# Cross-attention's key and value projections moved into the self-attention stage of a decoder layer

### What is the reference?

```python
# self-attention, 16 heads of 32, with relative positions
q, k, v = heads(x @ Wq + bq), heads(x @ Wk + bk), heads(x @ Wv + bv)
scores = (q k^T + rel_q(q, dist_emb) + rel_k(k, dist_emb)) / sqrt(32)
ctx = softmax(scores) @ v
x = layernorm(x + post_ln(ctx @ Wo + bo + x))
# cross-attention, 16 heads of 64, causal; k and v come from ctx_1024, which is an input
q = x @ Wq + bq;  k = ctx_1024 @ Wk + bk;  v = ctx_1024 @ Wv + bv
out = softmax(mask(q k^T) / sqrt(64)) @ v @ Wo + bo
x = layernorm(x + out)
# then slot attention, 16 experts, tokens attending to slots, layernorm
```

### What does the change do?

- Self-attention projects cross-attention's k and v as well, two pairs of heads in each quad: per pair 4 matmuls of 512 columns for k and 16 of 128 columns for v, spread over the ticks by `KV_AT`. ScalarE evicts them, and they are stored to HBM. ctx_1024 is loaded once per sequence (1 MB), the weights of k and v per pair (512 KB).
- To make room, the transposed scores of self-attention have two heads' space in place of four, and its context is made in two halves; the two band windows lie packed in three PSUM banks, not four.
- Cross-attention keeps all eight weight blocks of q on chip, loads x once per sequence, and loads k and v of each pair (256 KB each). Its softmax tiles have two sets of buffers and its turns lag a whole pair; v's bias is added on ScalarE when the context is evicted.

```diff
-Q_AT, K_AT, HI_AT = [5, 6, 7, 8], [10, 11, 12, 13], [9, 14]
-V_AT, V_OUT_AT, LOAD_AT, CX_OUT_AT = {0: [0], 1: [1, 2], 2: [3]}, 2, 3, 4
+Q_AT, K_AT, HI_AT = {5: [0], 6: [1], 7: [2], 8: [3]}, {13: [0, 1], 14: [2, 3]}, [9, 15]
+V_AT, V_OUT_AT, LOAD_AT = {0: [0], 1: [1, 2], 2: [3]}, 2, 3
+HALF = NT // 2
+CX_AT, CX_OUT_AT = [HALF + LAG_A, LAG_A], [HALF + LAG_A + 1, LAG_A + 1]
+KV_AT = [[1, 2, 3, 4, 5, 6, 7, 8, 9, 10, 11, 11, 12, 13, 14, 15], list(range(NT)), list(range(NT)),
+         [0, 1, 2, 3, 4, 4, 5, 6, 7, 7, 8, 9, 10, 10, 11, 12]]
...
-        pt = sb("a_pt", [P, HQ, T4, S])
+        pt = sb("a_pt", [P, 2, T4, S])
         v = [sb(f"a_v{i}", [P, S]) for i in range(4)]
-        cx = sb("a_cx", [P, S])
         ident = sb("a_ident", [P, P])
-        ps_q = ps("a_ps_q", [P, 2, 512])
-        ps_k = ps("a_ps_k", [P, 2, 512])
+        oc = sb("a_oc", [P, K4, S])
+        okv = [sb(f"a_okv{i}", [P, 2, K4, P]) for i in range(2)]
+        kv = [sb(f"a_kv{i}", [P, S]) for i in range(2)]
+        bk = sb("a_bk", [P, XP])
+        ps_b = ps("a_ps_b", [P, 3 * 512])
+        ps_q, ps_k = ps_b[:, 128:128 + WIN], ps_b[:, 128 + WIN:128 + 2 * WIN]
+        ps_o = ps("a_ps_o", [P, 512])
         ps_s = [ps(f"a_ps_s{i}", [P, 512]) for i in range(2)]
         ps_t = ps("a_ps_t", [P, 512])
...
+            def store_kv(g, n):
+                sp.wait_ge(sem["a_kv_out"], 4 * g + n + 1)
+                settle()
+                sp.dma_start(dr[("b_k", "b_v")[n % 2]](2 * g + n // 2), kv[n % 2][:, :])\
+                    .then_inc(sem[f"a_kv_stored{n % 2}"], 16)
...
-                w = 384 - P * t
-                for kind, src, table, out in (("q", qs, eq, ps_q), ("k", ks, ek, ps_k)):
-                    free = NT * g + i
-                    if counts(free):
-                        pe.wait_ge(sem[f"a_{kind}_staged"], free)
-                    for n in range(2):
-                        mm = pe.matmul(out[:, n, 0:WIN // 2], src[j % 2][:, h, t * P:(t + 1) * P],
-                                       table[:, w + n * (WIN // 2):w + (n + 1) * (WIN // 2)], start=True, stop=True)
-                    mm.then_inc(sem[f"a_{kind}_band"], 1)
+                w, free = 384 - P * t, NT * g + i
+                rows = slice(t * P, (t + 1) * P)
+                if counts(free):
+                    pe.wait_ge(sem["a_q_staged"], free)
+                pe.matmul(ps_q[:, 0:384], qs[j % 2][:, h, rows], eq[:, w:w + 384], start=True, stop=True)
+                if counts(free):
+                    pe.wait_ge(sem["a_k_staged"], free)
+                pe.matmul(ps_q[:, 384:WIN], qs[j % 2][:, h, rows], eq[:, w + 384:w + WIN], start=True, stop=True)
+                pe.matmul(ps_k[:, 0:256], ks[j % 2][:, h, rows], ek[:, w:w + 256], start=True, stop=True)\
+                  .then_inc(sem["a_q_band"], 1)
+                pe.matmul(ps_k[:, 256:WIN], ks[j % 2][:, h, rows], ek[:, w + 256:w + WIN], start=True, stop=True)\
+                  .then_inc(sem["a_k_band"], 1)
...
-            def context(g, j):
-                pe.wait_ge(sem["a_pt_out"], NT * g + NT)
-                if inside(g + 2):
+            def context(g, j, half):
+                pe.wait_ge(sem["a_pt_out"], NT * g + HALF * (half + 1))
+                pe.wait_ge(sem["a_v_out"], g + 1)
+                if half == 0 and inside(g + 2):
+                    pe.wait_ge(sem["a_lo"], 2 * (g + 2) + 1)
+                elif half == 0:
+                    pe.wait_ge(sem["a_cx_out"], 2 * g)
+                elif inside(g + 2):
                     pe.wait_ge(sem["a_v_out"], g + 3)
-                for r in range(T4):
-                    for h in range(HQ):
-                        mm = pe.matmul(ps_c[D * h:D * (h + 1), :], v[j][:, r * P + D * h:r * P + D * (h + 1)],
-                                       pt[:, h, r, :], start=(r == 0), stop=(r == T4 - 1))
+                else:
+                    pe.wait_ge(sem["a_cx_out"], 2 * g + 1)
+                for n in range(2):
+                    for late in range(2):
+                        for hh in range(2):
+                            r, h, row = 2 * late + n, 2 * half + hh, D * (2 * late + hh)
+                            mm = pe.matmul(ps_c[row:row + D, :], v[j][:, r * P + D * h:r * P + D * (h + 1)],
+                                           pt[:, hh, r, :], start=(n == 0), stop=(n == 1))
                 mm.then_inc(sem["a_cx_ready"], 1)
+            def project_kv(g, j, m):
+                c, kind, n = m // 8, m // 4 % 2, m % 4
+                if m == 0 and j == 0:
+                    pe.wait_ge(sem["a_oc_in"], 4 * g + 16)
+                if m % 8 == 0:
+                    pe.wait_ge(sem[f"a_okv_in{c}"], 16 * g + 16)
+                if n == 0 and counts(4 * g + m // 4):
+                    pe.wait_ge(sem["a_kv_out"], 4 * g + m // 4)
+                if kind == 0:
+                    mm = pe.matmul(ps_o[:, :], okv[c][:, 0, n, :], oc[:, n, :], start=(n == 0), stop=(n == K4 - 1))
+                else:
+                    for k in range(K4):
+                        mm = pe.matmul(ps_o[:, n * P:(n + 1) * P], oc[:, k, n * P:(n + 1) * P], okv[c][:, 1, k, :],
+                                       start=(k == 0), stop=(k == K4 - 1))
+                if n == 3:
+                    mm.then_inc(sem["a_kv_ready"], 1)
...
-                    act.activation(st[h % 2][:, t, :].rearrange("p (a n) -> p a n", a=2),
-                                   src[:, :, 0:WIN // 2], ACT.Copy).then_inc(sem[f"a_{kind}_staged"], 1)
+                    act.activation(st[h % 2][:, t, :], src, ACT.Copy).then_inc(sem[f"a_{kind}_staged"], 1)
...
+            def kv_out(g, j, n):
+                act.wait_ge(sem["a_kv_ready"], 4 * g + n + 1)
+                if counts(2 * g + n // 2):
+                    act.wait_ge(sem[f"a_kv_stored{n % 2}"], 16 * (2 * g + n // 2))
+                if n % 2 == 0:
+                    act.activation(kv[n % 2][:, :], ps_o[:, :], ACT.Identity, bias=bk[:, 2 * j + n // 2:2 * j + n // 2 + 1])\
+                       .then_inc(sem["a_kv_out"], 1)
+                else:
+                    act.activation(kv[n % 2][:, :], ps_o[:, :], ACT.Copy).then_inc(sem["a_kv_out"], 1)
+                if n == 3 and j == 3 and inside(g + 1):
+                    act.dma_start(oc[:, :, :], dr["a_oc"](g + 1)).then_inc(sem["a_oc_in"], 16)
+                if n % 2 and inside(g + 1):
+                    act.dma_start(okv[n // 2][:, :, :, :].rearrange("p a k n -> p (a k n)"),
+                                  dr["b_wkv"](2 * ((j + 1) % 4) + n // 2)).then_inc(sem[f"a_okv_in{n // 2}"], 16)
...
+                if i == HALF:
+                    dve.wait_ge(sem["a_cx_ready"], 2 * g + 1)
+                dve.tensor_copy(pt[:, h % 2, :, t * P:(t + 1) * P],
                                 ps_t[:, :].rearrange("p (r n) -> p r n", r=T4)).then_inc(sem["a_pt_out"], 1)
-            def cx_out(g, j):
-                dve.wait_ge(sem["a_cx_ready"], g + 1)
-                if counts(g):
-                    dve.wait_ge(sem["a_stored"], 16 * g)
-                dve.sem_inc(sem["a_dve_waited"], 1)
-                dve.tensor_scalar(cx[:, :], ps_c[:, :], cols[:, j, 2:3], None, ALU.add).then_inc(sem["a_cx_out"], 1)
+            def cx_out(g, j, half):
+                rows, others = slice(64 * half, 64 * half + 64), slice(64 - 64 * half, 128 - 64 * half)
+                moved = v[(j + 3) % 4]
+                dve.wait_ge(sem["a_cx_ready"], 2 * g + half + 1)
+                dve.tensor_copy(moved[rows, :], ps_c[others, :]).then_inc(sem["a_cx_moved"], 1)
+                dve.wait_ge(sem["a_cx_moved"], 2 * g + half + 1)
+                dve.scalar_tensor_tensor(moved[rows, :], ps_c[rows, :], cols[rows, j, 2:3], moved[rows, :],
+                                         ALU.add, ALU.add).then_inc(sem["a_cx_out"], 1)
...
-        cT = [sb(f"b_cT{i}", [P, K4, S]) for i in range(2)]
-        w = {n: [sb(f"b_w{n}{i}", [P, K4, P]) for i in range(2)] for n in "qkv"}
-        bqk = [sb(f"b_bqk{i}", [P, 2]) for i in range(2)]
-        bv = [sb(f"b_bv{i}", [P, P]) for i in range(2)]
+        wq = sb("b_wq", [P, XP, K4, P])
+        cols = sb("b_cols", [P, XP, 2])
         qT = [sb(f"b_qT{i}", [P, S]) for i in range(2)]
         kT = [sb(f"b_kT{i}", [P, S]) for i in range(2)]
         v = [sb(f"b_v{i}", [P, T4, P]) for i in range(2)]
-        sc = [sb(f"b_sc{i}", [P, S]) for i in range(NP)]
-        mx = sb("b_mx", [P, NP])
-        sm = sb("b_sm", [P, NP])
-        inv = sb("b_inv", [P, NP])
-        pt = [sb(f"b_pt{i}", [P, 2, T4, S]) for i in range(2)]
+        sc = [[sb(f"b_sc{j}{i}", [P, S]) for i in range(NP)] for j in range(2)]
+        mx, sm, inv = ([sb(f"b_{n}{j}", [P, NP]) for j in range(2)] for n in ("mx", "sm", "inv"))
+        pt = sb("b_pt", [P, 2, T4, S])
         cx = [sb(f"b_cx{i}", [P, S]) for i in range(2)]
         mask = sb("b_mask", [P, S])
         ident = sb("b_ident", [P, P])
-        ps_p = ps("b_ps_p", [P, 2, 512])
```

(156 more changed lines are left out.)

262 lines of the change are left out of this document (118 added, 144 removed).

### Where does the old version spend its time?

How to read it: one execution, slowest core, us unless ns; L and a number is a source line. 1 busy time by engine, 2 the same in 40 slices (tenths; PEclk the granted TensorE clock), 3 DMA queues, 4 the chain that set the end, 5 groups by cost and what they waited for, 6 DMA issues and landing times. The chain is left out here.

```text
span 4272.1 us, 67667 instructions
## 1 busy us (share of the span) xinstructions
PE 3681.4 (86%) x19584; PEld 2298.4 (54%) x19584; DVE 2230.7 (52%) x6128; ACT 1678.6 (39%) x3639; POOL 1859.8 (44%) x1684
## 2 busy tenths in 40 slices
PE   6988888888888886769999999999989987788686
PEld 4766666667676674325556666655545552122244
DVE  4666676767666665773554555455523231111155
ACT  4666666666666664333333333333312110000023
POOL 3766666667676665433444444444511100000012
PEclk9999999999999998989999999999989998898798
DMA  6999999999999997455555555555355328999723
GB/s 246 399 375 391 386 385 374 386 369 386 373 388 377 385 387 295 142 176 194 180 180 175 173 172 176 179 178 180 128 183 186 107 74 350 420 421 421 290 79 118
DMA packets 544321, 1151.74 MB, mean 270 GB/s; under 512 B 34240, under 2 KB 206912, under 8 KB 494912
## 3 DMA queue, kind: packets, MB, share of 16 engines
q1 hardware_dynamic: 539520, 1141.13, 71.7%
q10 hardware_dynamic: 4032, 7.34, 0.5%
q0 software_dynamic: 512, 0.26, 0.0%
HBM read 745.46 MB, written 403.18 MB: 269 GB/s over the span
## 5 line engine op out<-in xcount | busy, mean ns | idle before, releaser
L433 POOL TENSOR_SCALAR a_sc<-a_sc,a_inv 128x512 f32<-128x512 f32 x512 | 818.5, 1602 | 383.1 <-DVE a_inv L383 313.1
L1004 POOL TENSOR_SCALAR b_sc<-b_sc,b_inv 128x128 f32<-128x128 f32 (+3 forms) x512 | 549.6, 1082 | 657.5 <-DVE b_inv L957 657.5
L284 ACT ACTIVATE a_stage_q<-a_ps_q 128x640 f32<-128x640 f32 x512 | 360.0, 703 | 469.8 <-PE a_ps_q L201 442.5
L962 DVE COPY b_pt<-b_ps_t 128x128 f32<-128x128 f32 (+3 forms) x512 | 250.2, 489 | 547.3 <-PE b_ps_t L863 547.3
L390 DVE COPY a_pt<-a_ps_t 128x512 f32<-128x512 f32 x512 | 353.6, 691 | 280.3 <-PE a_ps_t L187 242.3
L376 DVE CUSTOM_DVE_ANT_0 a_sc<-a_ps_s,a_rq 128x512 f32<-128x512 f32 x512 | 353.9, 691 | 197.2 <-PE a_ps_s L177 145.0
L918 ACT ACTIVATE b_sc<-b_sc,b_mx 128x128 f32<-128x128 f32 (+3 forms) x512 | 281.0, 550 | 446.7 <-DVE b_mx L951 446.7
L274 ACT ACTIVATE a_sc<-a_sc,a_mx 128x512 f32<-128x512 f32 x512 | 370.5, 724 | 77.5 <-DVE a_mx L376 75.9
L175 PE MATMUL a_ps_s<-a_ks,a_qs 128*128 128x512 f32 x512 | 261.2, 510 | 139.4 <-DMA a_rk<-band_k 103.9
L284 ACT ACTIVATE a_stage_k<-a_ps_k 128x640 f32<-128x640 f32 x512 | 359.1, 701 | 30.4 <-DMA band_k<-a_stage_k 30.4
L187 PEld LDWEIGHTS a_ps_t<-a_ident,a_sc 128*128 128x128 f32 x2048 | 249.9, 145 | 218.2 <-issue 201.2
(11 more groups left out here) (200 smaller groups left out, 6159.5 us busy)
## 6 DMA issues: line engine op xcount, KB each, us to landing
band_q<-a_stage_q SPq DMA_DIRECT2D x128, 1280.0 KB, 9.0
band_k<-a_stage_k SPq DMA_DIRECT2D x128, 1280.0 KB, 11.6
a_rk<-band_k SPq DMA_DIRECT2D x128, 1024.0 KB, 13.9
a_rq<-band_q SPq DMA_DIRECT2D x256, 512.0 KB, 14.6
d_w<-in_e_W SPq DMA_DIRECT2D x32, 4096.0 KB, 36.9
b_xT<-x1T SPq DMA_DIRECT2D x64, 1024.0 KB, 5.7
b_cT<-in_ctxT SPq DMA_DIRECT2D x64, 1024.0 KB, 8.4
d_wg<-in_e_Wg SPq DMA_DIRECT2D x16, 4096.0 KB, 28.0
```

Of the source, the lines that this page charges most:

```text
L284: act.activation(st[h % 2][:, t, :].rearrange("p (a n) -> p a n", a=2), src[:, :, 0:WIN // 2], ACT.Copy).then_inc(sem[f"a_{kind}_staged"], 1)
L433: pool.tensor_scalar(sc[n][:, :], sc[n][:, :], inv[:, n:n + 1], None, ALU.mult)\
L1004: pool.tensor_scalar(sc[i][:, 0:width(i)], sc[i][:, 0:width(i)], inv[:, i:i + 1], None, ALU.mult).then_inc(sem["b_normed"], 1)
```

### What were the times without the change?

| what | value |
|---|---|
| median of three runs | 4261.78 us |
| the profiled execution | 4274.03 us, span 4272.1 us |
| busy share of the span: TensorE, VectorE, ScalarE, GpSimd | 86%, 52%, 39%, 44% |
| mean granted TensorE clock | 0.942 |
| cross-attention's matmuls, first to last start | 1931.1 to 3105.5 us |
| HBM traffic | 745.46 MB read, 403.18 MB written |

### Faster or slower?

The edit saved 4.0% of the run time.

The changed kernel takes 4093.81 us (median of four runs, 4092.59 to 4095.31) against 4263.24 us for the kernel before on the same chip (four runs): a ratio of 0.960, 95% interval 0.958 to 0.962, or 169 us less.

The account below looks back on a forecast made before the run. Self-attention was taken as bound by DMA with TensorE 87% busy, cross-attention by TensorE alone. From 4262 us, plus 323 for self-attention, minus 467 for cross-attention, other stages unchanged: 4118 us, range 4030 to 4215 us.

Parts of the forecast that it names:

- self-attention's loss: Self-attention: each of 32 quads takes 10.1 us longer with the added k and v work, a cost of 323 us.
- cross-attention's gain: Cross-attention: each of 64 pairs takes 7.3 us less without making k and v, a gain of 467 us.
- self-attention takes 15.2 us of matmuls per quad and comes to 61 us: Self-attention: 15.2 us added to TensorE's 44.4 us make 59.6 us; with some waiting, 61 us per quad against 50.9.
- the 1.4 foreseen: Self-attention: about 1.4 us of TensorE waiting stay per quad, after new work fills the old 6.5 us of idle time.
- DMA would need 57 us per quad, so both limits are nearly full: Self-attention: DMA moves 19.4 MB per quad and gets 2.4 MB more; at 381 GB/s that is 57 us.
- cross-attention loses 7.6 us per pair and waits 0.3 us: 10.7 us: Cross-attention: k and v, 3.8 us each, leave the 18.0 us pair; 10.4 us of TensorE and a little waiting make 10.7.
- the 10.4 foreseen: Cross-attention: 10.4 us of TensorE work left per pair once k and v are made elsewhere.
- The other side: Both attention stages: idle time unfilled, quad 66.1 us (cost 486); softmax chain holds pair at 11.5 (gain 416); 4332 us; slower 0.06.

Follow-up runs that it names:

- the two DMA bound variants: The changed kernel with 18 of 20 new matmuls per pair left out, 4023.57 us; and with neither new matmuls, evictions nor traffic, 3846.66 us.

### Why was the prediction right in its total and off in both of its terms?

**The main cause.** The changed kernel takes 4093.8 us, 169 us less. Cross-attention's k and v matmuls left a stage in which TensorE was the only limit (busy 98%, DMA share 0.54) and went to one limited by DMA (share 0.99), where TensorE stood idle 13% of the time. From its first score tile to its last, the first stage lost 374 us, 5.9 us per pair of heads; the second grew by 215 us, 6.7 us per quad. Their difference, 159 us, and 24 us saved between the stages make the 178 us between the two profiled executions (169 us between the medians), with 4 us lost elsewhere. (Of the 24 us, about 5 lie between cross-attention's first matmul of q and its first score tile, where k and v of the first pair are no longer made; the rest wasn't tried apart.)

How the work fitted in: from the first score tile of self-attention to the last TensorE was busy 1391.7 us before and 1768.5 us after, which is 43.6 and 55.4 us per quad (four heads of one sequence). Of these 11.8 us more, 5.0 us went into time in which TensorE had been idle, and 6.7 us made the quad longer, from 50.3 to 57.0 us.

**The total** was forecast as 4118 us in a range of 4030 to 4215 us. The direction and the size held (144 us foreseen), but self-attention's loss was put 108 us too high (323 against 215) and cross-attention's gain 93 us too high (467 against 374), and the two errors cancelled. That the total came within 24 us is luck. The 24 us saved between the stages were put at nothing.

**Step: "self-attention takes 15.2 us of matmuls per quad and comes to 61 us".** The mechanism was right: idle time of TensorE is filled, and its own work becomes the limit. With the new traffic left out and the matmuls kept, a quad took 56.9 us, and with both 57.0 us. The size was wrong by 4.0 us. 3.4 of them are the matmuls' term: TensorE's busy time grew by 11.8 us, not 15.2. Another 0.8 is its old work, 44.4 us as counted in the middle of the stage against 43.6 over all of it. The idle time left, 1.7 us, was close to the 1.4 foreseen.

Two things lie between 15.2 and 11.8. The 15.2 was twice a sum of two groups' busy times, and groups of overlapping matmuls add up to more than the engine's time: by the starts of the matmuls the two projections took 7.0 us of each pair, 14.0 us for two pairs. The other 2.2 us are busy time that the old work lost, and the clock has a part in it. The kernel before waited once in each quad for over 3 us (24 times between 200 and 1400 us, 18 of them for a band), and at 23 of these waits the granted clock fell to 0.50, which is 1.2 of 2.4 GHz, and matmuls took about twice as long. Here are the end of such a wait and eight instructions of self-attention's own v projection behind it, the stretch around them (PE busy first; the clock third from the end), and eight instructions of the same projection after the change:

```profile
830.12 0.79 PE L175 MATMUL a_ps_s<-a_ks,a_qs 128*128 128x512 f32 x1 [3.63 <-DMA a_rk<-band_k]
832.63 1.91 PE L225 MATMUL a_ps_c<-a_wv,a_xT 128*128 128x128 f32 x8
```
```profile
830.00:834.00 4.00, 3.88 (x16) 3.70 (x17) 1.79 (x5) 1.66 (x3) 1.06 (x2) 0.50 1.05 432
```
```profile
825.01 1.05 PE L259 MATMUL a_ps_c<-a_wv,a_xT 128*128 128x128 f32 x8
```

Busy time times what was missing of the clock, added up us by us, is 53.5 us of that stretch before, 2.3 us per quad, and 6.4 us after, 0.3 per quad. The clock isn't the whole account: in the kernel with neither the new matmuls nor the new traffic it stood at 0.99 too, and TensorE was busy 43.3 us per quad all the same, with some 135 waits in that stretch, most of them short, against 81. What many short waits add to the busy time wasn't tried.

**Step: "DMA would need 57 us per quad, so both limits are nearly full".** With 18 of the 20 new matmuls per pair left out and all traffic kept, a quad took 54.5 us at 396 GB/s. The kernel before moved 381 GB/s, which was taken as the ceiling and was not quite it. DMA is the lesser of the two limits by 2.4 us, and its new traffic cost 0.1 us beside the matmuls: without either addition a quad took 49.1 us, with the traffic and a tenth of the matmuls 54.5, with the matmuls alone 56.9, with both 57.0. The Trainium skill, *DMA: Bandwidth & Descriptors* (Specifications), gives about 358 GB/s as the limit of HBM per core, as half of what two cores have. One core alone moved 396 here, so that half didn't bind it, and the measurement decides.

**Step: "cross-attention loses 7.6 us per pair and waits 0.3 us: 10.7 us".** It came to 12.25 us in the steady part. The start, about 18.0 us per pair, was right (18.02 by the evictions of q), though the division given for it, 64 pairs between 1931 and 3106 us, makes 18.4. By the starts of matmuls in the trace before, k took 3.44 us and v 3.58 us of a pair, 7.0 us and not 7.6: the same overcounting. Next, q's four k-steps, run two and two before, stand one by one between turns and take 4.0 us in place of 3.5. And 0.9 us of stalls came up, where 0.2 us had been: the copies that free the turns' PSUM buffers wait behind four scalings on VectorE. With these copies interleaved with the scalings, nothing else changed, the pair fell to 11.55 us and the kernel to 4063.1 us.

**The part of it that no busy share showed.** With 3 us of q's matmuls left out, a pair still took 11.5 us (and 11.0 us with VectorE's copies interleaved as well), so TensorE's work was not the only limit any more. TensorE and VectorE waited for each other by turns: VectorE stood idle 2.93 us in each pair during the context and the next first scores. With the context moved behind those scores (and q's last two steps one and two turns earlier) and no work left out, the pair fell to 10.99 us and the kernel to 4026.1 us, TensorE busy 98.6%. That leaves about 10.8 us as TensorE's own work, near the 10.4 foreseen; the 1.3 us by which the changed kernel's pair is longer than 10.99 come from the order of the programs, for no work was left out. *TensorE: Matmul & The Clock Gate* (Part 2) of the Trainium skill says that matmuls stay in program order and only weight loads are pulled ahead. The trace agrees: q's matmul, which needs nothing from VectorE, stands behind a turn that waits 0.57 us.

**The other side**, 4332 us, took the idle time of self-attention as not filled, a quad at 66.1 us, and cross-attention held by its softmax chain at 11.5 us per pair. Its first half didn't come: TensorE's waits for the bands, 68.2 us in a stretch of 1200 us, are gone from the list after. With the same traffic and the new matmuls left out they were 84.5 us; the matmuls fill the time in which the bands arrive. Its second half came and was exceeded, 12.25 us per pair, for another reason: the hand-overs above, and not the chain.

### What carries over to other kernels?

Work moved from a stage bound by TensorE to one bound by DMA cost there the larger of the two new needs (7.8 us of matmuls, 5.4 of traffic, 7.9 together), not their sum, and two runs that leave out one each show which. Price the moved matmuls by their spacing in the trace (14.0 us here), not by the sum of their groups' busy times (15.2), and expect that the host stage may lose some busy time when its waits go (11.8 net). When the fullest engine's load drops by 40%, as here, look for the next limit in the hand-overs of its in-order program (which copy stands behind what, which engine has nothing to do meanwhile), for these cost 1.3 us of 12.25 here while no engine but TensorE was over 75% busy.

### What did the runs show of the hardware?

- Granted clock in self-attention was 0.94 before, with a wait of over 3 us in each quad, and 0.99 after. Between 200 and 1400 us it stood at 1.2 GHz in 23 places before, about one per quad, and in 2 after, both beside idle times of over 6 us. It was 0.99 too in the kernel without any of the new work, though TensorE idled 11.5% of that stretch; its longest wait for a band was 1.9 us, and the clock fell in 4 places. With the traffic and a tenth of the matmuls, waits for a band of up to 5.9 us, it was 0.96, with 21 places. So these kernels don't rank by the share of idle time; those with long single waits had the lower clock. (Each of these stretches also has idle times of some 6 us with no releaser in the trace: the kernel before has six, the others two.) Which part of the rearrangement shortened the waits wasn't tried.
- One core's DMA queues moved 393 to 396 GB/s of mixed reads and writes at share 1.01 in the two DMA bound variants, and 381 at share 0.99 in the kernel before.
